# Every fourth maximum of the attention tail on ScalarE, with its mask added by two matmuls

### What does this kernel compute?

```python
scores = jnp.einsum('hbnd,hbdm->hbnm', f_self, f_other)
masked = a_h * scores
masked = jnp.where(masked >= 0, masked, 0.2 * masked)
masked = masked / jnp.sqrt(jnp.float32(ATT))
masked = masked + jnp.where(a_h == 0, jnp.float32(-1000000000.0), jnp.float32(0.0))
attn = jax.nn.softmax(masked, axis=-1)
...
node_features = jnp.einsum('bhnm,bhmo->bhno', attn, feats)
```

### What does the change do?

In the tail, items with u % 4 == 1 have their maximum done by ScalarE, in place on the item's PSUM bank, one step after their score matmul. TensorE adds the mask in two matmuls of 64 rows each: the first two steps after the score, ahead of the exponent of the item before, and the second behind the item's own exponent. VectorE leaves these items out. That is 30 of the 119 items. The order of all other instructions stays.

```diff
 def moved(u):
 
-    return u < TAIL and u % 8 in MOVED
+    return u % 8 in MOVED if u < TAIL else u % 4 == 1
...
@@ TensorE, tail_item(u)
                 if u == TAIL + 1:
                     first_mask(TAIL - 1)
+                if TAIL < u - 2 < ITEMS and moved(u - 2):
+                    first_mask(u - 2)
                 if TAIL < u and u - LAG_TAIL < ITEMS:
                     exponent_b(u - LAG_TAIL)
-                if u - LAG_TAIL == TAIL - 1:
-                    second_mask(TAIL - 1)
+                    if moved(u - LAG_TAIL) and u - LAG_TAIL >= TAIL - 1:
+                        second_mask(u - LAG_TAIL)
...
@@ VectorE, tail_item(u)
-                relu_b(u)
+                if not moved(u):
+                    relu_b(u)
...
@@ ScalarE, tail_item(u)
+                if TAIL < u - 1 < ITEMS and moved(u - 1):
+                    relu_moved(u - 1)
                 if TAIL < u and u - LAG_TAIL < ITEMS:
                     exp_b(u - LAG_TAIL)
```

### What did one profiled run look like?

The page is one execution under the profiler, slowest core; times in us unless marked ns, Lnnn a source line. Parts: engine busy times, 40 slices in busy tenths (PEclk is TensorE's granted clock), DMA queues, the critical chain, the costliest instruction groups (busy, mean ns, idle before and its releaser), DMA issues.

```text
span 764.2 us, 12993 instructions; the slowest of 8 cores (760.0 to 764.2 us)
## 1 busy us (share of the span) xinstructions
PE 700.1 (92%) x4594; PEld 285.0 (37%) x4594; DVE 616.6 (81%) x1524; ACT 474.1 (62%) x923; POOL 228.4 (30%) x229
## 2 busy tenths in 40 slices
PE   4876799999999999999999999999889998999994
PEld 1632223333333433333343433334222224554542
DVE  3797998999999999999999999999898984110024
ACT  3301005999898999899888998889675772101100
POOL 1112233344434444353443543443332300000000
PEclk9655555999999999999999999999997999999998
DMA  8352435455454535845365555423141000000001
GB/s 184 89 156 80 124 113 144 120 158 136 125 161 109 157 106 140 215 114 151 80 191 137 142 138 150 114 60 89 38 132 54 27 1 1 2 1 1 2 14 27
DMA packets 32570, 76.08 MB, mean 100 GB/s; under 512 B 13994, under 2 KB 14378, under 8 KB 32506
## 3 DMA queue, kind: packets, MB, share of 16 engines
q1 hardware_dynamic: 32506, 75.27, 36.7%
HBM read 74.45 MB, written 0.77 MB: 98 GB/s over the span
## 4 chain that ended last, share of the span: by engine, by line
PE 72%; DVE 18%; ACT 5%; issue 4%; DMA 1%; SPq 0%; DVEq 0%
PE pW L665 16%; PE pW L815 12%; PE pW L654 12%; PE pW L622 11%; PE pW L629 9%; DVE pW L964 5%; DVE pW L916 5%; PE pW L576 3%; PE pW L505 3%; DVE pW L927 3%; ACT E L1260 2%; PE pW L567 1%; PE pW L746 1%; PE pW L819 1%; ACT pW L1252 1%
## 5 line engine op out<-in xcount | busy, mean ns | idle before, releaser
L1260 ACT ACTIVATE E<-pW 125x500 f32<-125x500 f32 x576 | 303.7, 592 | 36.8 <-PE pW L654 32.4
L927 DVE CUSTOM_DVE_ANT_0 pW<-pW,M 125x500 f32<-125x500 f32 x456 | 299.4, 693 | 12.9 <-PE pW L576 11.8
L622 PE MATMUL pW<-FS,FO 49*125 49x500 f16 x576 | 209.7, 418 | 4.5 <-DVE SH L954 1.8
L964 DVE SCALAR_TENSOR_TENSOR pW<-pW,MT 125x500 f32<-125x500 f32 x291 | 196.8, 697 | 5.6 <-PE pW L622 4.6
L654 PE MATMUL pW<-FQ,FO 49*125 49x500 f16 x576 | 190.2, 407 | 11.2 <-DVE pW L964 5.8
L1252 ACT ACTIVATE pW<-pW 125x500 f32<-125x500 f32 x285 | 161.6, 585 | 47.0 <-PE pW L622 44.5
L576 PE MATMUL pW<-FO,FS 49*125 49x500 f16 x456 | 174.2, 402 | 2.8 <-ACT ON L1245 2.0
L1410 POOL TENSOR_SCALAR M<-A 125x1000 bf16<-125x1000 f32 x72 | 73.7, 1024 | 309.8 <-PE pW L629 187.3
L629 PE MATMUL pW<-MT,ident 64*125 64x500 bf16 (+1 forms) x570 | 156.9, 381 | 0.0
L665 PE MATMUL pW<-E,VA 125*17 125x500 f32 x1152 | 152.4, 601 | 2.4 <-ACT OT L1299 2.1
L622 PEld LDWEIGHTS pW<-FS,FO 49*125 49x125 f16 x576 | 72.5, 134 | 145.6 <-issue 75.2
(11 more groups left out here) (101 smaller groups left out, 292.8 us busy)
## 6 DMA issues: line engine op xcount, KB each, us to landing
A<-in_adj SPq DMA_DIRECT2D x72, 437.5 KB
AT<-in_adj_turned SPq DMA_DIRECT2D x72, 437.5 KB
A<-in_adj SPq DMA_DIRECT2D x72, 50.8 KB
AT<-in_adj_turned SPq DMA_DIRECT2D x72, 50.8 KB
E<-in_x_turned SPq DMA_DIRECT2D x3, 250.0 KB, 5.0
X<-in_x SPq DMA_DIRECT2D x2, 375.0 KB
out<-H SPq DMA_DIRECT2D x6, 125.0 KB
WA<-in_layer_weights SPq DMA_DIRECT2D x4, 96.0 KB, 5.2
```

The source lines that it names most:

```text
L622: mm(bank_b(u)[0:P, 0:C], FO[rows_of(h), h // 2, P * i:P * i + P], FS[rows_of(h), h // 2, C * k:C * k + C], start=True, stop=True).then_in ...
L927: v.tensor_tensor_reduce(pu, pu, M16[:, p % M_RING, C * a:C * a + C], 1.0, NEG, ALU.add, ALU.max, cm[:, p // NJ % 2, h, 1 + at:2 + at]).th ...
L964: v.scalar_tensor_tensor(out=pu, in0=pu, scalar=0.0, op0=ALU.max, in1=MT[:, e % RING, i % 2, :], op1=ALU.add).then_inc(relu_done, 1)
L1260: nc.scalar.activation(place_e(u), bank_b(u)[0:P, 0:C], ACT.Exp, scale=0.2 / SCORE_SCALE ** 2).then_inc(exp_done, 1)
```

### What were the times without the change?

| | |
|---|---|
| Time, median of 3 runs | 766.42 us |
| Profiled execution, its own time | 766.02 us |
| Its span on the slowest core | 764.2 us |
| TensorE matmul busy | 700.1 us (92%) |
| VectorE busy | 616.6 us (81%) |
| ScalarE busy | 474.1 us (62%) |
| GpSimd busy | 228.4 us (30%) |
| Mean granted TensorE clock | 0.915 |

### What was predicted before the run?

The prediction took a wait cycle between TensorE and ScalarE to bound the tail: 3.86 us against 3.11 over some 29 rounds, 22 us more, plus about 7 us for low-clock stretches, giving 795 us, range 781 to 815.

### What happened to the run time?

The edit cost 5.4% of the run time.

The changed kernel takes 807.15 us (median of 4 runs, 802.79 to 814.79) against 766.72 us for the kernel before: 1.0538 times as long, with a 95% interval of 1.0448 to 1.0627 (such intervals stand in brackets below). The runs scatter more than before because the cores of one run differ. In the four runs the fastest core took 791.0 to 793.9 us and the slowest 801.0 to 813.0; in the profiled execution of the kernel before the cores lay between 760.0 and 764.2 us. So every core lost about 31 us, and the slowest one 7 to 21 us on top.

What follows compares the result with a forecast made beforehand.

Steps and rivals of the forecast that it cites:

- The loop: Tail: TensorE's first mask waits for ScalarE's maximum, whose successor waits behind two exponentials; 3.86 us for four items against 3.11.
- values: TensorE's values product in the tail, between the exponent of item m-1 and the next scores: 0.97 us of the 3.86.
- from the second mask's start to the exponential's: Tail, from TensorE's second mask matmul starting to ScalarE's exponential starting: 0.47 us of the 3.86.
- The loop's price over the tail: Tail: 3.86 us against 3.11 for four items, over some 29 rounds, claimed to add 22 us.
- the clock's reason: Tail: TensorE busy only 68% of 3.86 us was taken to bring stretches at a lower granted clock, about 7 us.
- The 7 us of the forecast: Tail: an estimate added for stretches at a lower granted clock, after a 69% busy stretch was followed by 0.52.
- The rival that the prediction named: Tail: ScalarE runs ahead and sets the pace at 2.75 us for four items, about 756 us; chance of faster 0.08.

### Why was the prediction right in direction and size, and where a step of it missed?

The change has every fourth maximum of the tail done by ScalarE and its mask added by two TensorE matmuls. It costs 40 us, and the runs put it down to two things of about the same size: the place where TensorE waits for ScalarE's maximum, ahead of work that is ready without it, and the mask matmuls themselves. With ScalarE still doing the 30 maxima, but the mask matmuls left out and the wait put behind the values product, the kernel took 764.6 us, no slower than before. With the first mask and its wait moved behind the values alone it took 789.4 us; with the mask matmuls left out alone, 787.2 us; with both as the change has them, 807.2 us. ScalarE's additional work costs nothing by itself. The fastest cores of these four kernels took 758.3, 766.6, 776.7 and 791.0 us: there the place of the wait costs 18 to 24 us and the mask matmuls 8 to 14. The rest of the masks' price stands on cores that spend part of the tail at the lower of TensorE's two clock levels, 1.2 instead of 2.4 GHz (half clock), and the time is that of the slowest core.

**The loop was forecast, and it is there.** The prediction added up a cycle from ScalarE's maximum through the first mask, the exponent of the item before, the values, the second mask and two exponentials to the next maximum, 3.86 us for four items. Measured at full clock: 3.80 to 3.87 us. Two of its terms, read one by one, hold too: values 0.96 us (forecast 0.97), from the second mask's start to the exponential's 0.41 (forecast 0.47). Taking one exponential out of the loop gave 3.35 us; leaving the two mask matmuls out of it, 3.41; putting the first mask behind the values, 2.85. With the exponential taken out, the fastest cores came down to 773.7 to 776.1 us, but the time stayed at 810.6 us, as other cores were long at half clock. No engine is full in the loop. TensorE idles 1.0 us a round at the head of its queue although the exponent that stands behind the waiting mask is ready: its maximum on VectorE ended over a microsecond earlier. The Trainium skill says in "TensorE: Matmul & The Clock Gate", Part 3 (The mechanism), that matmuls start and end strictly in program order; the trace agrees, with that idle 1.00 us.

**The loop's price over the tail was set too low.** The forecast was 22 us: 29 rounds of 3.86 less 3.11 us. The 30 rounds took 29.3 us more on a core of the changed kernel with the clock near full (119.8 against 90.5 us), which is 3.99 us a round against 3.02. The sum set a regular round, 3.86 us, against a mean of all rounds, 3.11 us, which already held the long ones: those at the turn of the shifts and of the results and a few at half clock. These stayed long (4.0 to 5.1 us after), while the regular rounds went from 2.5 to 3.1 us up to 3.83.

**The step that missed is the clock's reason.** The prediction took TensorE's idle time in the loop (busy 68%; measured 72% at full clock) for what brings the half clock, since a stretch of 69% in the kernel before was followed by one at 0.52, and added 7 us for it; the mask matmuls had no term of their own at half clock. That share of idle time is not enough by itself. With the mask matmuls left out and the wait where the change has it, TensorE was busy for 67 to 71% at the granted clock of 1.00 for 60 us on end; with the first mask put behind the values it was busy for 98.8% and one core stayed at 0.50 for 70 us. Idle time has a part in it all the same: when the wait of the changed kernel was filled with repeated score matmuls, TensorE was busy for 94% and more from 600 to 655 us and all eight cores held 1.00, where five of the eight lay at 0.72 to 0.84 in the changed kernel.

What the runs show in its place is that the mask matmuls make the stretches at half clock longer and dearer. Between 540 and 690 us no core spent more than 22 us at half clock in the kernel before or in the changed kernel without its masks; with the masks the longest stay was 75 us in the changed kernel, 78 us with the first mask behind the values, and 82 us in the kernel before with the mask matmuls added. A round at 1.2 GHz takes 3.86 us in the kernel before, 4.75 us in the changed kernel without its masks, 5.1 to 5.6 us in the changed kernel and 5.28 us in the kernel before with the mask matmuls added. Adding them there, with ScalarE left as it was, was enough for 806.0 us; that is more than the 20 to 25 us that they cost in the four kernels above, and why is open.

In the changed kernel the half clock is the 7 to 21 us by which the slowest core lies above the fastest: in one execution a core with about 6 us at half clock took 791.8 us, one with 75 us 813.0. The 7 us of the forecast lie near the 9 us that the median leaves above the floor (40 us less 31) by luck: they were added for the idle time alone, with no sum behind them.

**The rival that the prediction named was off in both its numbers.** It said that with the loop slack ScalarE would set the pace at 2.75 us and bring the time to 756 us. With loop and mask matmuls both gone the rounds were indeed ScalarE's, mostly 2.51 to 2.59 us, and yet the time was 764.6 us. VectorE's relief is worth 1.5 us (764.6 against 766.1 us measured beside it), because ScalarE becomes full at almost the pace that VectorE had in the quiet rounds before, 2.51 to 2.59 us too.

What stays open is what makes the clock fall and rise. With the first mask behind the values one core remained at half clock for more than 70 us where its neighbour, with the same instructions, was back after about 10. In the changed kernel two of eight cores held full clock from 600 to 655 us, also with the same instructions as the rest. Filling TensorE's wait brought 9.5 us back (797.7 us), all of it above the floor of 790 us. So idle time in the wait is part of what costs the slowest core its time, but no run shows why some cores go without.

### What carries over to other kernels?

Before work is moved to an engine with time to spare, follow one item through all queues: when its place in the queue of engine A stands behind work that waits for engine B, and B's wait for A stands ahead of work that does not need it, the round is the sum of the links, whatever the busy shares say. Put a wait where the item's own data is needed, behind everything that is ready without it. Price added matmuls at the half clock too when the stretch is seen to fall there, and look at the slowest core: a kernel's floor and its scatter can have different causes.

### What did the runs show of the hardware that was not expected?

- A core can stay at a granted clock of 0.50 for 70 us while TensorE is busy for 98.8% of every 10 us, and another core of the same run, with the same instructions, returns after three rounds (about 10 us). In one execution of the kernel with the first mask behind the values that is 798.9 against 767.5 us.
- Where a first mask stands directly ahead of the exponent onto the same bank, the kernel makes TensorE wait by semaphore for the end of its own matmul, because the two use different rows of the array. The Trainium skill says in "TensorEngine Tiling (Array Packing)", Gotcha 1, that different row tiles cannot access the same PSUM bank at the same time and that software must see to it; no run here leaves the wait out. The exponent then starts 0.43 us after the mask at full clock, where matmuls without such a wait follow each other by 0.21 us. The weight load of the exponent stood idle for 0.39 to 0.46 us a round (0.87 at half clock), as in this timeline of core 3 of the kernel with the mask behind the values:

```profile
599.38 0.37 PE L629 MATMUL pW<-MT,ident 64*125 64x500 bf16 x1
...
599.81 0.14 PEld L654 LDWEIGHTS pW<-FQ,FO 49*125 49x125 f16 x2 [0.39 <-PE pW L629]
```
